# Cross attention with float32r parts, two heads stacked on the partitions, pipelined groups and a plain maximum per chunk

**Profiler page.** The page is one execution under the profiler, slowest core; times in us unless marked ns, Lnnn a source line. Parts: engine busy times, 40 slices in busy tenths (PEclk is TensorE's granted clock), DMA queues, the critical chain, the costliest instruction groups (busy, mean ns, idle before and its releaser), DMA issues. The chain is left out here.

```text
span 3457.3 us, 66202 instructions
## 1 busy us (share of the span) xinstructions
PE 2909.1 (84%) x17320; PEld 1603.3 (46%) x17321; DVE 2269.4 (66%) x7762; ACT 1816.1 (53%) x3180; POOL 311.9 (9%) x133
## 2 busy tenths in 40 slices
PE   6887599898989898989896577768888679999999
PEld 4666233232323232323232455534444368888887
DVE  3555688787868787878785577767777533333333
ACT  5667266665656565656563366745555332222222
POOL 1122000000000000000000477600000000000000
PEclk9999599999989999999998788879999799999999
DMA  6777914333333342423334344443322410000000
GB/s 219 281 264 263 212 41 75 69 72 72 72 72 72 62 81 52 77 63 72 72 72 96 106 151 140 146 116 84 80 81 74 127 37 24 25 24 25 24 29 26
DMA packets 142386, 324.09 MB, mean 94 GB/s; under 512 B 53832, under 2 KB 82040, under 8 KB 136312
## 3 DMA queue, kind: packets, MB, share of 16 engines
q1 hardware_dynamic: 137323, 305.84, 34.3%
q0 software_dynamic: 4752, 14.76, 1.3%
HBM read 200.32 MB, written 112.84 MB: 91 GB/s over the span
## 5 line engine op out<-in xcount | busy, mean ns | idle before, releaser
L861 DVE CUSTOM_DVE_ANT_0 cross_junk<-bank,cross_mask_max 128x400 bf16<-128x400 f32 x2121 | 1095.5, 573 | 257.8 <-issue 136.3
L845 ACT ACTIVATE cross_probs<-bank 128x512 f32<-128x512 f32 (+1 forms) x1664 | 864.7, 602 | 459.5 <-PE bank L785 458.7
L722 PE MATMUL bank<-cross_k_stack,cross_q_stack 96*128 96x401 bf16 (+1 forms) x2122 | 733.6, 350 | 53.6 <-DMA cross_v_aug<-scratch_v 26.5
L785 PE MATMUL bank<-cross_q_stack,cross_k_stack 99*128 99x512 bf16 (+1 forms) x1664 | 648.8, 390 | 98.7 <-issue 98.7
L722 PEld LDWEIGHTS bank<-cross_k_stack,cross_q_stack 96*128 96x128 bf16 x2122 | 207.4, 99 | 666.8 <-DVE cross_mx L861 554.3
L802 PE MATMUL bank<-cross_probs,cross_v_aug 128*17 128x512 f32 (+1 forms) x3328 | 438.8, 599 | 7.5 <-ACT cross_probs L845 7.5
L1830 ACT ACTIVATE expert_h<-bank 128x512 f32<-128x512 f32 x192 | 114.9, 600 | 437.3 <-PE bank L1764 437.2
L785 PEld LDWEIGHTS bank<-cross_q_stack,cross_k_stack 99*128 99x128 bf16 (+1 forms) x1664 | 167.0, 100 | 283.5 <-issue 137.9
L1525 DVE CUSTOM_DVE_ANT_0 self_junk<-bank,causal_q 128x128 bf16<-128x128 f32 (+3 forms) x534 | 245.4, 488 | 67.2 <-PE bank L1399 32.5
L1508 ACT ACTIVATE self_probs<-bank 128x256 f32<-128x256 f32 (+3 forms) x512 | 196.9, 442 | 128.9 <-PE bank L1475 126.6
L1399 PE MATMUL bank<-self_k_stack,self_q_stack 96*128 96x128 bf16 (+3 forms) x534 | 168.0, 324 | 36.8 <-DMA self_vs<-scratch_vs 18.8
(11 more groups left out here) (192 smaller groups left out, 4046.6 us busy)
## 6 DMA issues: line engine op xcount, KB each, us to landing
cross_k_stack<-scratch_k SPq DMA_DIRECT2D x216, 200.1 KB, 7.3
scratch_k<-prep_k_part SPq DMA_DIRECT2D x48, 400.2 KB, 5.1
cross_v_aug<-scratch_v SPq DMA_DIRECT2D x36, 442.0 KB, 11.2
prep_ctx_sb<-ctx_t SPq DMA_DIRECT2D x9, 1601.0 KB, 8.3
prep_mask_b<-mask POOLq DMA_DIRECT2D x9, 1601.0 KB, 7.0
cross_mask_max<-scratch_mask SPq DMA_DIRECT2D x36, 400.2 KB, 3.2
cross_mask_exp<-scratch_mask SPq DMA_DIRECT2D x9, 1601.0 KB, 15.2
scratch_v<-prep_v_aug SPq DMA_DIRECT2D x8, 1768.0 KB, 8.7
```

Source lines behind the costliest of these rows:

```text
L722: mm(bank[:, 0:w], q_stack[0:PARTS, h, tt * P:(tt + 1) * P], k_stack[0:PARTS, h, lo:lo + w], start=True, stop=True).then_inc(m_sems[0], 1)
L785: mm(bank[0:r, :], k_stack[0:ROWS, h, j * P:j * P + r], q_stack[0:ROWS, h, :], start=not masked, stop=True, skip_group_check=masked).then_ ...
L845: act.activation(probs[0:r, step % 2, hh, :], bank[0:r, :], ACT.Exp).then_inc(s_sems[1], 1)
L861: dve.tensor_tensor_reduce(junk[:, (mr.n + mr.before) % 2, 0:w], bank[:, 0:w], mask_max[:, tt, lo:lo + w], 1.0, -FLT_MAX, ALU.add, ALU.max ...
```

**Old kernel.**

| what | value |
|---|---|
| measured times | 3466.86, 3461.58, 3454.21 us |
| span of the profiled execution | 3457.3 us |
| busy: PE, DVE, ACT, PE weight loads | 2909.1, 2269.4, 1816.1, 1603.3 us |
| 800 to 1100 us (inside the cross phase): PE, DVE, ACT busy of 300 us | 278.87, 245.73, 195.16 us |
| DVE maximum of a chunk, 128x400 | 573 ns mean, x2121 |
| ACT exponential, 128x512 | 602 ns mean; eight in a row took 4.13 us |
| PE weight load of 128 columns | 99 ns (bfloat16, cross), 188 ns (float32r, experts) |
| DVE: output copy 692 ns, reciprocal 253, output scaling 425, maximum over the chunks 220, cast of 16 maxima 182 | mean ns of one |
| ACT copy of three rows of 512 | 580 ns |
| PE transposes per group: three rows of maxima 222 ns, output 281 ns | mean ns of one |
| 0 to 400 us (prepare): PE, DVE, ACT busy, DMA share | 289.85, 208.48, 240.25 us, 0.74 |

**Reference program.**

```python
B, S, D, KEYS, H, DK = 8, 512, 256, 1601, 16, 16
q = split_heads(layernorm(x) @ W_q.T + b_q)
k = split_heads(ctx_1024 @ W_k.T + b_k)
v = split_heads(ctx_1024 @ W_v.T + b_v)
scores = einsum('bhqd,bhkd->bhqk', q, k) / sqrt(DK)
scores = where(mask, scores, -1e9)
attn = softmax(scores, axis=-1)
x = x + einsum('bhqk,bhkd->bhqd', attn, v).transpose(0, 2, 1, 3).reshape(B, S, D) @ W_o.T + b_o
x = x + ffn(layernorm(x))        # self attention and experts, not touched
```

**Modification.** Queries and keys are split into two float32r parts instead of three bfloat16 parts, so that a head needs three products (48 rows) and two rows of maxima, 50 in all. Two heads are stacked, at partitions 0 and 64, and matmuls of the two halves alternate. The mask is added to a chunk by TensorE if there is a mask at all (a flag per batch), so VectorE only reduces the bank. The chunks have four banks and the scores three. The first three scores of the next tile, also of the next group, are issued ahead of a tile's products. The output copy and the rows of maxima move from VectorE to ScalarE. In the prepare phase the casts and subtractions become fewer, and the stored keys take 2 parts of 4 bytes instead of 3 of 2 bytes.

```diff
-CHUNKS = []
...
+CHUNKS = ((0, 402), (402, 400), (802, 400), (1202, 400))
+RH, RK, SHIFT = 64, 3 * DK + 2, 32
...
-                key_part(0, 1)
-                key_part(1, 0)
+                keys_high(1)
...
-        "k": scratch("k", (3, B, D, KEYS), BF16), "q": scratch("q", (B, PARTS, NG, HG * S), BF16),
+        "k": scratch("k", (2, B, D, KP)), "q": scratch("q", (B, P, NG, 2 * S)),
...
-        k_stack = sb("k_stack", [ROWS, H, KEYS], BF16)
-        q_stack = sb("q_stack", [ROWS, H, S], BF16)
+        k_stack = sb("k_stack", [P, PAIRS, KP], F32R)
+        q_stack = sb("q_stack", [P, PAIRS, S], F32R)
...
+            def chunk(mr, at, g, e, masked):
+
+                pair, tt, c = UNITS[at]
+                lo, w = CHUNKS[c]
+                out = mr.acquire()[:, 0:w]
+                if masked:
+                    mm(out, ident_b, mask_max[:, tt, lo:lo + w], start=True, stop=False, skip_group_check=True)
+                mm(out, q_stack[half(e), 2 * g + pair, tt * P:(tt + 1) * P],
+                   k_stack[half(e), 2 * g + pair, lo:lo + w], start=not masked, stop=True,
+                   skip_group_check=masked).then_inc(m_sems[0], 1)
...
+            def next_scores(sr, mr, g, j, units, at, masked):
+
+                score(sr, g, 0, j, masked)
+                chunk(mr, at, units, 1, masked)
+                score(sr, g, 1, j, masked)
+                chunk(mr, at, units, 0, masked)
+                score(sr, g, 2, j, masked)
+                chunk(mr, at + 1, units, 1, masked)
+                return at + 1, units
...
+                for g in range(NG):
+                    for j in range(NKT):
+                        score(sr, g, HG - 1, j, masked)
+                        at, units = opened
+                        chunk(mr, at, units, 0, masked)
...
+                        after = (g, j + 1) if j < NKT - 1 else ((g + 1) % NG, 0)
+                        opened = next_scores(sr, mr, *after, units, at, masked)
+                        products(b, g, sr, j)
...
+            def outputs(b, g):
+
+                act.wait_ge(m_sems[0], b * M_U + (M_FIRST + (g - 1) * G_M + 2 * NATURAL_AT + 1))
+                act.wait_ge(pv_done, b * PV_STEPS + (g * NKT + 2))
+                act.activation(o_t[:], pv, ACT.Copy).then_inc(pv_copied, 1)
...
-                dve.tensor_tensor_reduce(junk[:, (mr.n + mr.before) % 2, 0:w], bank[:, 0:w], mask_max[:, tt, lo:lo + w], 1.0,
-                                         -FLT_MAX, ALU.add, ALU.max, mx[:, tt * HG + hh, c:c + 1])\
-                    .then_inc(m_sems[1], 1)
+            def unit_max(mr, at):
+                pair, tt, c = UNITS[at]
+                for e in (1, 0):
+                    bank = mr.take()
+                    dve.tensor_reduce(mx[:, tt * HG + 2 * pair + e, c:c + 1], bank[:, 0:CHUNKS[c][1]], AX.X, ALU.max)\
+                        .then_inc(m_sems[1], 1)
```

More of the change, by code:

```diff
@@ L52 @@
 FLT_MAX = 3.4028234e38
-CHUNKS = []
-for _c in range(4):
-    _lo = sum(w for _, w in CHUNKS)
-    CHUNKS.append((_lo, -(-(KEYS - _lo) // (4 - _c))))
+KP = KEYS + 1
+CHUNKS = ((0, 402), (402, 400), (802, 400), (1202, 400))
 NCH = len(CHUNKS)
+RH, RK, SHIFT = 64, 3 * DK + 2, 32
+HI_AT, LO_AT, LAST_AT = 0, DK, SHIFT + 2
+PAIRS = H // 2
 Q_BLOCKS = ((0, 2, 4), (1, 5), (3,))
@@ L261, in prepare_phase @@
         sb, sem = m.sb, m.sem
-        ident_f, ident_b, half, row_c, bk = (consts[n] for n in ("identf", "identb", "half", "row_c", "bk"))
+        ident_f, half, row_c, bk = (consts[n] for n in ("identf", "half", "row_c", "bk"))
         bq, bv = row_c[:, 0:D], row_c[:, D:2 * D]
@@ new lines, in _ @@
+                    sp.wait_ge(k_lo_ready, b * KT + (1 + KT))
+                    apart(sp, waits_apart)
+                    store_keys(0, 1)
+                    sp.wait_ge(k_hi_ready, b * KT + 2)
+                    apart(sp, waits_apart)
+                    store_keys(1, 0)
+                    sp.wait_ge(ln_done, b + 2)
+                    apart(sp, waits_apart)
+                    sp.dma_start(x_in[:], x[next_batch(b + 1)]).then_inc(x_dma, 16)
+                    sp.wait_ge(m_sems[1], b * M_U + (M_FIRST + NKT + 4 + N_M))
@@ L431, in _ @@
                         last.then_inc(m_sems[0], 1)
-                    wait_split(pe, q_split, b)
-                    for n in range(H // 2):
+                    pe.wait_ge(q_lo_ready, b + 1)
+                    pe.wait_ge(q_copied, b + 1)
+                    for n in range(PAIRS):
                         ring, full = ((mr, m_sems[0]), (sr, s_sems[0]))[n % 2]
[L436 to L440, removed]
+                        bank = ring.acquire()
+                        for tt in range(TT):
+                            two = q_nat[:, tt, 2 * n:2 * n + 2, :].bitcast(F32).rearrange("p h c -> p (h c)")
+                            last = tr(bank[:, tt * P:(tt + 1) * P], two, ident_f[:])
                         last.then_inc(full, 1)
@@ L497, in _ @@
-                key_part(0, 2)
+                for n in range(1, PAIRS, 2):
+                    bank = sr.take()
+                    act.activation(q_stack[:, n, :], bank[:, 0:S], ACT.Copy).then_inc(s_sems[1], 1)
                 act.wait_ge(live_ready, b + 1)
[L500 to L503, removed]
+                bias_mask(b + 1)
                 sr.end()
@@ L585, in _ @@
                         .then_inc(m_sems[1], 1)
-                remainder(0, 0)
-                remainder(0, 1)
+                keys_low(0)
                 normalise(v, b + 1)
                 dve.wait_ge(q_stored, 16 * b + 16)
[L591 to L595, removed]
+                for n in range(0, PAIRS, 2):
+                    bank = mr.take()
+                    dve.tensor_copy(q_stack[:, n, :], bank[:, 0:S]).then_inc(m_sems[1], 1)
+                keys_low(1)
                 queries(mr)
-                remainder(1, 1)
                 dve.wait_ge(q_ready, b + 1)
@@ L603, in _ @@
                 v.end(), mr.end()
[L607 to L627, removed]
+UNITS = [(pair, tt, c) for tt in range(TT) for pair in range(2) for c in range(NCH)]
@@ new lines, with units_begun, first_unit @@
+TURN, NATURAL_STEP, ROWS_STEP = NKT - 3, 3, NKT - 2
+EXTRA_STEPS = (0, 2, 5, 7, 9, NKT - 2)
+def units_begun(j):
+    return (1 if j in EXTRA_STEPS or j == NATURAL_STEP else 0) + 2
+AHEAD = sum(units_begun(j) for j in range(TURN, NKT))
+NATURAL_AT = sum(units_begun(j) for j in range(NATURAL_STEP))
+def first_unit(j):
+    if j >= TURN:
+        return sum(units_begun(i) for i in range(TURN, j))
+    return AHEAD + sum(units_begun(i) for i in range(j)) - (1 if j > NATURAL_STEP else 0)
+assert first_unit(TURN - 1) + units_begun(TURN - 1) == len(UNITS)
@@ L628, in cross_phase, with sb, sem @@
+def cross_phase(nc, sems, psum, consts, scr, ones):
+    G_M, G_S = 2 * len(UNITS) + 1, NKT * HG + 2
     M_U, S_U = NG * G_M, NG * G_S
     PV_STEPS = NG * NKT
-    M_FIRST, S_FIRST = HG * TT * NCH + 1 + AHEAD, HG - 1
+    M_FIRST, S_BEFORE = 2 * (len(UNITS) + AHEAD), 2
+    S_FIRST = S_BEFORE + HG - 1
     with ExitStack() as ctx:
-        m = Memory(nc, ctx, sems, "cross", banks)
-        sb, sem, pv = m.sb, m.sem, m.pv
+        def sb(name, shape, dt=F32):
+            return ctx.enter_context(nc.sbuf_tensor(f"cross_{name}", shape, dt))
+        def sem(name):
+            return sems.enter_context(nc.semaphore(f"cross_{name}"))
+        m_banks = [psum[:, i * 512:(i + 1) * 512] for i in range(4)]
+        s_banks = [psum[:, i * 512:(i + 1) * 512] for i in range(4, 7)]
+        pv = psum[:, 7 * 512:8 * 512]
@@ L679, in _ @@
             load_group(0, 0)
-            for tt in range(TT):
-                load_mask_max(0, tt)
+            sp.dma_start(mask_max[:], scr["mask"][0]).then_inc(mask_max_dma, 16)
             for g in range(1, NG):
@@ L709, in _ @@
                 sp.wait_ge(s, KQV * (B + 1))
-            for s in mask_max_dma + [mask_exp_dma]:
+            for s in (mask_max_dma, mask_exp_dma):
                 sp.wait_ge(s, 16 * (B + 1))
+        @block.gpsimd
+        def _(pool):
+            for e in range(2):
+                at = e * RH + SHIFT
+                pool.dma_start(k_stack[at:at + 2, :, :].rearrange("p r n -> p (r n)"),
+                               ones[0:2].rearrange("r h n -> r (h n)")[:, 0:PAIRS * KP]).then_inc(ones_dma, 16)
+            pool.memset(neg_nat[:].bitcast(F32), 0.0).then_inc(setup, 1)
+            pool.wait_ge(flag_dma, 32)
+            pool.tensor_tensor(either[:], flags[:, 0:B], flags[:, 1:B + 1], ALU.add).then_inc(flags_ready, 1)
         @block.tensor
@@ L715, in _ @@
             mm, tr = pe.matmul, pe.transpose
-            pe.wait_ge(ones_dma, 16)
-            pe.wait_ge(flag_dma, 16)
-            def max_chunk(mr, g, hh, tt, c):
-                h, (lo, w) = HG * g + hh, CHUNKS[c]
-                bank = mr.acquire()
-                mm(bank[:, 0:w], q_stack[0:PARTS, h, tt * P:(tt + 1) * P], k_stack[0:PARTS, h, lo:lo + w],
-                   start=True, stop=True).then_inc(m_sems[0], 1)
```

(108 more changed lines are left out.)

314 lines of the change are left out of this document (145 added, 169 removed).

**After the run.** The kernel needs nearly the same time, 0.37% more.

The changed kernel took 3472.99 us, the median of 20 runs (3459.25 to 3486.67); the kernel before took 3460.34 us in 20 runs beside it. The ratio is 1.0037, with a 95% interval of 1.0024 to 1.005: slower by 0.4%.

The account below looks back on a forecast made before the run. VectorE, at about 33 us, was the largest engine total per cross-phase group, with TensorE open; 35 us per group instead of 43 takes off 32 x 8 = 256 us, plus 5 us in prepare: 3200 us, between 3090 and 3340.

Parts of the forecast that it names:

- A group of 43 us beside the gaps: Cross phase before the change: thirteen groups in 600 us, less three gaps of 13.9 us, give 43 us per group.
- No engine fills those 43 us: Cross-phase group before the change: VectorE's work takes 35 us of 43, running dry at each tile's and group's end.
- VectorE still needs up to 0.49 us per chunk: Cross phase after the change: VectorE's time per chunk stays up to 0.49 us, about 33 us per group.
- the two halves of the partitions overlap: Cross-phase matmuls on TensorE: overlap taken as likely, about 28 us per group instead of 40 one after the other.
- the rival that rested on no overlap: Cross phase: halves do not overlap, weight loads partly exposed; 46 us per group, about 3560 us; chance of slower 0.04.
- I expect 35 us per group: Cross phase after the change: 35 us per group with four chunk banks and early scores, taking off 256 us.
- I count 5 us gained: Prepare phase: fewer casts face more bytes, for a gain of 5 us.
- The gap per batch stays: Cross phase, turn to the next batch: the issue gap of 13.9 us per batch remains, as the program's shape does.

**Why the prediction was wrong.**

The forecast was 3200 us, the time 3472.99 us. The main cause: the cross phase's groups have hardly become shorter at full clock, 41.15 to 39.5 us where 43 to 35 us was expected, because a tile remains a ring of waits on TensorE that no engine's total shows. What this and the prepare phase gained was paid back by a stop at each group's end, which takes TensorE's clock down (65 us), and by masks that TensorE now adds ahead of the loop (45 us). That the kernel ends within 0.4% of the kernel before is luck: gains and losses of some 50 us each cancel.

1. **A group of 43 us beside the gaps** was too much. By the distances of the output copies it takes 41.15 us. The thirteen ends were counted in a window of 600 us that holds only twelve whole groups, and the turns to the next batch cost more than the 13.9 us gap that was taken off. This alone overstated the gain by 1.85 x 32 = 59 us. **"No engine fills those 43 us"** was not right either: TensorE's matmuls are busy for 40.05 of 41.12 us there, and a tile's nine matmuls and its products, at 0.22, 0.18 and 0.98 us from start to start, make 4 x 0.22 + 5 x 0.18 + 0.98 = 2.76 us of the 2.91 us that a tile took. The kernel before was nearly at TensorE's pace.
2. **"VectorE still needs up to 0.49 us per chunk"** was right: ten maxima in a row took 5.06 us, the last one 0.57 us, so (5.06 - 0.57) / 9 = 0.50 us from start to start, with or without the mask in the instruction. **That the two halves of the partitions overlap** was right too: two float32r matmuls of different halves started 0.01 us apart, and the rival that rested on no overlap, 46 us per group, did not come. The Trainium skill says in "TensorEngine Tiling (Array Packing)", section "PSUM Bottleneck", that packing the array speeds up TensorE but not the emptying of PSUM; the trace agrees, with 0.50 us per chunk as before.
3. **"I expect 35 us per group"** failed: it was taken from the largest engine total, VectorE's 33 us, and a small margin. The totals of VectorE and ScalarE, 33 and 30 us, were right (33.3 and 29.9 us busy in a group with hardly any half clock); what no total holds is the order of the waits. A tile runs in TensorE's program order: products (1.05 us), the tile's last score, its exponential, the bank that this frees, the next tile's third score, products again. That is 2.62 us with four chunks, while ScalarE needs 2.07 us for its four exponentials and idles for the rest. With six chunks the chunks' wait for VectorE adds 0.42 us. The tile before the change took 2.91 us, so the average of 2.85 us gained almost nothing; nor did issuing the next group's scores early pay at a group's end, which costs 5.24 - 2.85 = 2.4 us beyond an average step, against 2.5 us before (its last four steps took 14.18 us in place of 4 x 2.91). With products over half of the queries (and the stop at the group's end filled), 0.42 us shorter, both steps fell by 0.43 us and the group at full clock from 39.4 to 34.9 us, where VectorE at last ran without a pause within the group; with products in bfloat16, 1.30 us shorter at half clock, both steps at half clock fell by 1.30 us; with half of the columns in each maximum the steps with six chunks fell to 2.62 us as well and those with four stayed. Neither VectorE nor ScalarE alone sets the pace. Against 35 us the miss is 4.5 x 32 = 144 us.
4. **The clock was not in the sum.** ScalarE copies the rows of maxima between two exponentials (2.43 us), TensorE stands for 1.8 us, and the granted clock often falls to half (1.2 GHz) within a microsecond of the stop: about 349 us of the loop ran at half clock, against 114 us before. With eight matmuls of zeros in that wait it was 167 us and the kernel took 3408.06 us, 65 us less for more work. Without the copies it took 3358.45 us: the stop costs another 1.6 us per group by itself. The Trainium skill describes in "TensorE: Matmul & The Clock Gate", section "HAM oscillation — how this bites in real kernels", a clock that falls again and again because TensorE waits between bursts. Its waits are for transfers and longer; here the same pattern follows a stop of 1.8 us, and the groups of the changed kernel take 40.1 to 45.0 us by their share of half clock.
5. **"I count 5 us gained"**, in the prepare phase, was right in direction; it gained 24.5 us between the two profiles (over the seven profiles with this prepare phase it ended after 363 to 381 us, against 388 us in the one before). But ahead of the loop the mask moved from VectorE's instruction to a TensorE matmul per chunk, at half clock, 1.07 us per chunk: 84 us for 48.5 us. With no mask there that stretch took 39.3 us and the kernel 3428.43 us, 45 us less.
6. **"The gap per batch stays"** was right: 13.8 us as before.

With 41.15 us per group before and no loss of clock, 39.5 us would have given 1.65 x 32 = 53 us. The additional 235 us at half clock, at 0.34 us each, took 80 us, which is the 27 us that the loop lost. From the forecast to the measured time the terms are 59 us for the group before, 144 us for the group after, 80 us for the clock and 35 us for the start of the cross phase, less 20 us that the prepare phase gained beyond its 5 us and 26 us that the self attention gained, which the forecast did not contain: 272 of 273 us.

Those 26 us, 395 us instead of 421 us with unchanged operations, came by luck. In the kernel before, VectorE stands for 2.6 to 3.2 us at each of the seven turns to the next batch there, just when a packet of the instruction queue starts; TensorE stops for some 2 us behind it, and its clock falls. Over that phase the queue moved 40 packets before and 3 after, and the gaps are gone. Open: why the changed program fetches less there, and whether a fourth bank for the scores, as before the change, would loosen the ring; neither was tried.

**What to carry to other kernels.**

Sum not only each engine's work but one round of the waits between engines, in the order of the slowest engine's program; here that round was 2.62 us, or 39.5 us per group, where the largest engine total gave 33 us. Small copies between two large instructions of another engine can stop TensorE at a boundary, and the price is the stop plus the clock after it; filling the wait with idle matmuls is a cheap way to measure that price. An operation moved to TensorE "only if it is needed" should be looked up in the part ahead of the loop as well, where it may always run.

**What the runs showed of the hardware.**

- A stop of 1.8 us at each group's end was followed by half clock: 13 of 24 groups without a batch turn had more than 8 us of it, and with the stop filled none of them had any. In the self attention of the kernel before, seven stops of 1.9 to 2.5 us came with 34 us at half clock; in the changed kernel, without them, the phase had none after its first 6 us.
- At each of these seven turns VectorE stood for 2.6 to 3.2 us with no wait that the profile shows, and a packet of the instruction queue q14 started 0.4 to 0.7 us into the gap. It looks like a wait for its own instructions; no run isolates it.
- A TensorE that the records show as busy is not a TensorE at full clock. With bfloat16 products it was busy 48.5 of 50 us and stayed at 0.53 of full speed in those windows, and at 0.52 over a loop of 1439 us; ahead of the loop the changed kernel was busy 82.6 of 84 us at 0.50. Less work per tile left the kernel at 3456.12 us, as much as the kernel before.
- Float32r weights of 128 columns took 0.18 us to load although only 50 rows were used, as with 128 rows in the experts (0.19 us).
